# Second attention: position bias and mask carried as extra rows of queries and keys, one product per step, keys laid out once

## The edit

- **Bias and mask as rows.** Partitions are cut into four groups of 32 (`HEAD_ROWS`), one for each key head: 16 rows of head dims, then three more, of which the queries hold slope, slope x position and 1 and the keys hold position, -1 and the mask's -3e38 or 0. The product of queries and keys then holds bias and mask. The mask matmul, `add_alibi`, `sc`, and the load of the whole `alibi` table are gone.
- **Keys once.** `kz` keeps for every batch four blocks of 128 columns, block c with rows only in group c and zeros elsewhere, so one product of 128 rows and 512 columns gives the scores of four heads, one of each key head. POOL's `block_keys` is gone. Constant rows and zeros are written once for all batches (`bias_rows`: two 128x2048 instructions on DVE, two on ACT), and the mask's row is copied into `kz` by four DMAs after that; `take_k` writes 16 rows of each group, two groups on DVE and two on ACT.
- **Queries wider.** `project_q` makes four tiles of 128 padded rows instead of two: 24 matmuls instead of 12. Key projection goes from 12 to 6. The query copy with its scale and rows is one DVE instruction of 128x512, `take_q`, in place of ACT's of 128x256.
- **Order.** `find_top` reads PSUM and comes first in DVE's step, after `take_q` at c = 2. `score` waits for `exp_done` of step n - 2, since the exponents read the scores from PSUM. The values' copy moves to ACT. The small weights are loaded in six DMAs instead of four and split through views, and POOL first clears the padded weights.

```diff
-        qt = m.sb("l1_qt", [P, 2, 2, S], F32)
-        kt = m.sb("l1_kt", [P, B, 2, S], F32)
-        kblock = m.sb("l1_kblock", [P, 2, 2, 8, S], F32)
+        qx = m.sb("l1_qx", [P, 2, QPK, S], F32)
+        kz = m.sb("l1_kz", [P, B, G1, S], F32)
...
             def project_q(b):
                 reach(pe, s["q_ready"], b)
                 pe.wait_ge(x_low, b + 1)
-                project(b, bq, wq, xT).then_inc(s["q_projected"], 1)
+                for j in range(QPK):
+                    done = project(b, bq[:, j, :], lambda c, k: wq[c][:, k, j], xT)
+                done.then_inc(s["q_projected"], 1)
...
-                if c % 2 == 0:
-                    pe.wait_ge(s["kblock_ready"], b * 2 + c // 2 + 1)
-                reach(pe, s["sc_ready"], n - 1)
-                nc.tensor.matmul(bS[c % 2][:].rearrange("p a b -> p (a b)"), qt[:, u, c // 2, :],
-                                 kblock[:, u, c // 2, 4 * (c % 2):4 * (c % 2) + 4, :].rearrange("p a b -> p (a b)"),
-                                 start=True, stop=False)
-
-                neg = r["maskneg"][0:1, b, :].unsqueeze(1).broadcast_to([1, 4, S])
-                nc.tensor.matmul(bS[c % 2][:], r["ones16"][0:1, :], neg, start=False, stop=True).then_inc(s["scored"], 1)
+                reach(pe, s["exp_done"], n - 1)
+                nc.tensor.matmul(bS[c % 2][:].rearrange("p g s -> p (g s)"), qx[:, u, c, :],
+                                 kz[:, b, :, :].rearrange("p g s -> p (g s)"), start=True, stop=True).then_inc(s["scored"], 1)
...
+            def bias_rows():
+                act.wait_ge(s["number_ready"], 1)
+                act.wait_ge(s["minus_ready"], 1)
+                for c in (2, 3):
+                    nc.scalar.activation(kz[:, :, c, :], number[:].unsqueeze(1).broadcast_to([P, B, S]), ACT.Identity,
+                                         scale=ident[:, c * HEAD_ROWS + DH1:c * HEAD_ROWS + DH1 + 1],
+                                         bias=minus[:, c:c + 1]).then_inc(s["k_rows_ready"], 1)
...
             def take_k(b):
                 act.wait_ge(s["k_projected"], b + 1)
-                nc.scalar.activation(kt[:, b], bS[b % 2][:, 0:2, :], ACT.Copy, scale=1.0 / WS).then_inc(s["k_ready"], 1)
+                for c in (2, 3):
+                    rows = slice(c * HEAD_ROWS, c * HEAD_ROWS + DH1)
+                    done = nc.scalar.activation(kz[rows, b, c, :], bS[b % 2][rows, 0, :], ACT.Copy, scale=1.0 / WS)
+                done.then_inc(s["k_taken"], 1)
...
+            def bias_rows():
...
+                dve.wait_ge(s["slopes_loaded"], 16)
+                for i in range(2):
+                    done = nc.vector.tensor_tensor(spread[:, i], slopes[:, :, 1].rearrange("p (c j) -> p j c", j=QPK),
+                                                   in_head[:, first + i, :].unsqueeze(1).broadcast_to([P, QPK, G1]), ALU.mult)
+                then(done)
+                then(nc.vector.tensor_reduce(row_slope[:].rearrange("p i j -> p (i j)"),
+                                             spread[:].rearrange("p i j c -> p (i j) c"), AX, ALU.add))
+                then(nc.vector.tensor_scalar(row_slope[:, 0, :], row_slope[:, 0, :], is_one[:], None, ALU.add))
...
+                for c in (0, 1):
+                    nc.vector.tensor_scalar(kz[:, :, c, :], number[:].unsqueeze(1).broadcast_to([P, B, S]),
+                                            in_head[:, first, c].unsqueeze(1), minus[:, c:c + 1], ALU.mult,
+                                            ALU.add).then_inc(s["k_rows_ready"], 1)
+                for j in range(QPK):
+                    done = nc.vector.tensor_scalar(q_rows[:, j, :], number[:], row_slope[:, 1, j:j + 1], row_slope[:, 0, j:j + 1],
+                                                   ALU.mult, ALU.add)
...
+            def take_q(b, u):
+                reach(dve, s["scored"], n_of(b, -NCH))
+                dve.wait_ge(s["q_projected"], b + 1)
+                nc.vector.scalar_tensor_tensor(out=qx[:, u], in0=bq[:], scalar=SCALE / WS, in1=q_rows[:],
+                                               op0=ALU.mult, op1=ALU.add).then_inc(s["q_ready"], 1)
...
-                nc.vector.tensor_reduce(ntop[:, t, :], sc[:, t], AX, ALU.max, negate=True).then_inc(s["ntop_ready"], 1)
+                nc.vector.tensor_reduce(ntop[:, t, :], bS[t][:], AX, ALU.max, negate=True).then_inc(s["ntop_ready"], 1)
...
+            sp.dma_start(slopes[:], r["slopes_in"]).then_inc(s["slopes_loaded"], 16)
             load_back(1)
+            sp.wait_ge(mask_ready, 1)
+            sp.wait_ge(s["k_rows_ready"], G1)
+            for c in range(G1):
+                at = c * HEAD_ROWS + DH1 + 2
+                sp.dma_start(kz[at:at + 1, :, c, :], r["maskneg"][:]).then_inc(s["k_masked"], 16)
...
+            r["slopes_in"] = t["alibi"][0:1, :, 0:2].broadcast_to([P, H1, 2])
```

More of the change, by code:

```diff
@@ L29 @@
 H1, G1, DH1 = 16, 4, 16
+QPK = H1 // G1
+HEAD_ROWS = 32
 CH = 4
@@ L1625, in attention1 @@
         back = m.sb("l1_back", [P, 2, K0, D], F32)
-        small_stage = m.sb("l1_small_stage", [P, sum(src.shape[-1] for src, _, _ in small)], F32)
+        small_stage = m.sb("l1_small_stage", [P, sum(src.shape[-1] for src, _, _, _ in small)], F32)
         mask = m.sb("l1_mask", [1, B * S], U8)
@@ L1831, in step @@
                     router.act_logits(act, 0, bx[:])
-                if ahead and c == 2:
-                    take_q(b + 1, 1 - u)
                 if live(2):
@@ new lines, in take_k @@
+            def take_k(b):
+                dve.wait_ge(s["k_projected"], b + 1)
+                for c in (0, 1):
+                    rows = slice(c * HEAD_ROWS, c * HEAD_ROWS + DH1)
+                    done = nc.vector.tensor_scalar(kz[rows, b, c, :], bS[b % 2][rows, 0, :], 1.0 / WS, None, ALU.mult)
+                done.then_inc(s["k_ready"], 1)
+            def take_q(b, u):
[3 more added lines that the diff above has]
+                                               op0=ALU.mult, op1=ALU.add).then_inc(s["q_ready"], 1)
@@ L1915, in step @@
                     take_moments(b + 2, u)
+                if ahead and c == 2:
+                    take_q(b + 1, 1 - u)
                 if live(0):
-                    add_alibi(b, c)
+                    find_top(b, c)
                 if ahead and c == 0:
@@ L1960, in step @@
                     router.dve_take_shares(dve, 0, bx[:])
+            bias_rows()
             at = 0
-            for q, (src, high, low) in enumerate(small):
+            for q, (src, view, high, low) in enumerate(small):
                 n = src.shape[-1]
@@ L1966, in _ @@
                 dve.wait_ge(small_high, q + 1)
-                nc.vector.scalar_tensor_tensor(out=low, in0=small_stage[:, at:at + n], scalar=WS, in1=high, op0=ALU.mult,
-                                               op1=ALU.subtract).then_inc(small_low, 1)
+                w = view(small_stage[:, at:at + n])
+                parts = [(low, w, high)] if len(w.shape) < 4 else [(low[:, c], w[:, c], high[:, c]) for c in range(G1)]
+                for to, full, most in parts:
+                    done = nc.vector.scalar_tensor_tensor(out=to, in0=full, scalar=WS, in1=most, op0=ALU.mult, op1=ALU.subtract)
+                done.then_inc(small_low, 1)
                 at += n
@@ L1988, in _ @@
             for n in range(8, 12):
-                take_v(n)
+                take_k(n)
             norm_x(1, 1)
             for n in range(12, B):
-                take_v(n)
+                take_k(n)
+                if n == 13:
+                    take_q(0, 0)
             dve.wait_ge(later_loaded, 16 * len(later))
@@ L2057, in _ @@
             at = 0
-            for src, _, _ in small:
+            for src, _, _, _ in small:
                 n = src.shape[-1]
```

136 lines of the change are left out of this document (72 added, 64 removed).

## What the kernel has to compute

```python
# b = batch, s = query position, t = key position, h = query head, g = h // 4 = its key head
xn = normalise(x)                                # rows of x
q  = xn  @ Wq                                    # (16, 128, 16 heads, 16)
k  = ctx @ Wk ; v = ctx @ Wv                     # (16, 128, 4 heads, 16)
sc = q[b,s,h] . k[b,t,g] / 4 + slope[h] * (t - s) + (0 where mask[b,t] else -3e38)
p  = softmax(sc, over t)
x += tanh(gate) * (concat_h(p @ v[g]) @ Wo)
```

## Where the time went without the edit

| what | before |
|---|---|
| median of three runs | 1672.87 us |
| profiled execution | 1672.83 us |
| its span, first to last instruction | 1671.1 us |
| PE, DVE, ACT, POOL busy | 89%, 76%, 62%, 50% |
| second attention, from its first load to the next stage's first matmul | 1188.4 to 1433.4 us |
| of it, before the first key projection | 1188.4 to 1197.0 us |
| key and value projections | 1197.0 to 1216.1 us |
| pipeline and its end | 1216.1 to 1433.4 us |

### Its profile

One profiled execution on the slowest core, in us unless ns is written; L12 is line 12 of the kernel. 1 busy time (PEld: TensorE's weight loads), 2 busy tenths in 40 slices (PEclk: granted clock), 3 DMA queues, 4 the chain that ended last, 5 costly groups with the idle time before them and its releaser, 6 DMA issues. The chain is left out here.

```text
span 1671.1 us, 39908 instructions
## 1 busy us (share of the span) xinstructions
PE 1492.4 (89%) x11666; PEld 1158.1 (69%) x11666; DVE 1275.9 (76%) x4644; ACT 1041.1 (62%) x3249; POOL 830.2 (50%) x1256
## 2 busy tenths in 40 slices
PE   0589999999999999999948869999599999999998
PEld 0478889888898888889834436777456666555554
DVE  5589999999999999999858545666378887565564
ACT  5578887788888887888733435555266777233322
POOL 0666666666666666766512773444466564000000
PEclk9999999999999999999969989999799999799999
DMA  7494300000000000000011643443322110000000
GB/s 304 154 232 105 76 0 0 0 0 0 0 0 0 0 0 0 0 0 1 2 68 49 208 149 117 126 127 120 137 62 69 61 61 9 1 12 2 14 13 14
DMA packets 75235, 95.69 MB, mean 57 GB/s; under 512 B 32139, under 2 KB 60299, under 8 KB 73607
## 3 DMA queue, kind: packets, MB, share of 16 engines
q1 hardware_dynamic: 68278, 75.53, 15.6%
q0 software_dynamic: 6864, 19.01, 3.1%
HBM read 62.74 MB, written 40.43 MB: 62 GB/s over the span
## 5 line engine op out<-in xcount | busy, mean ns | idle before, releaser
L665 ACT ACTIVATE prob<-bS,ntop 128x128 f32<-128x128 f32 x512 | 186.7, 420 | 4.1 <-DVE ntop L474 4.0
L569 POOL TENSOR_TENSOR rs<-ve,half 128x6 f32<-128x6 f32 x128 | 178.0, 1390 | 0.0
L649 ACT COPY pT<-bP 128x512 f32<-128x512 f32 x128 | 75.7, 591 | 144.1 <-PE bP L331 144.1
L577 POOL TENSOR_SCALAR kv<-kv,rs,nb 128x128 f32<-128x128 f32 x256 | 151.5, 598 | 27.5 <-POOL nb L572 27.5
L451 DVE SCALAR_TENSOR_TENSOR qn<-qn,mv,rs 128x128 f32<-128x128 f32 x512 | 155.5, 364 | 6.4 <-POOL rs L569 4.8
L322 PE MATMUL bS<-kT,qT 128*128 128x128 f32 x1024 | 138.2, 278 | 10.7 <-ACT prob L665 10.7
L298 PE MATMUL bq<-w,xq 128*128 128x256 f16 x1024 | 133.9, 274 | 6.5 <-DVE xq L423 6.5
L636 ACT ACTIVATE qT<-bqT,vecs 128x256 f32<-128x256 f32 x256 | 134.8, 595 | 3.4 <-PE bqT L282 3.3
L322 PEld LDWEIGHTS bS<-kT,qT 128*128 128x128 f32 x1024 | 126.1, 194 | 13.9 <-issue 12.6
L1819 ACT ACTIVATE l_prob<-l_sc,l_ntop 128x128 f32<-128x128 f32 x256 | 99.6, 391 | 55.0 <-DVE l_ntop L1874 53.7
L665 ACT ACTIVATION_READ_ACCUMULATOR prob<-bS,ntop 128x1 f32 x512 | 133.4, 261 | 0.0
(11 more groups left out here) (313 smaller groups left out, 4315.4 us busy)
## 6 DMA issues: line engine op xcount, KB each, us to landing
f_xblk<-by_slot SPq DMA_DIRECT2D x79, 132.0 KB, 2.1
by_slot<-zeros SPq DMA_DIRECT2D x1, 10112.0 KB, 35.6
l_back<-by_pick SPq DMA_DIRECT2D x16, 512.0 KB, 3.5
f_wstage<-by_expert SPq DMA_DIRECT2D x16, 480.0 KB, 3.5
l_piece<-in_f_w SPq DMA_DIRECT2D x16, 312.0 KB, 2.8
wo_stage<-in_wproj SPq DMA_DIRECT2D x8, 512.0 KB, 4.3
by_expert<-in_f_w SPq DMA_DIRECT2D x18, 128.0 KB, 2.8
x<-in_x SPq DMA_DIRECT2D x1, 2048.0 KB, 7.7
```

The lines of the kernel that those rows point to most:

```text
L569: nc.gpsimd.tensor_tensor(rs[:, t, :], ve[:], r["half"][:, 0:6], ALU.pow).then_inc(rs_ready, 1)
L577: done = nc.gpsimd.tensor_scalar(key, key, rs[:, t, 4 + j:5 + j], nb[:, t, j:j + 1], ALU.mult, ALU.add)
L665: done = nc.scalar.activation(prob[:, t, h, :], bS[:, h, :], ACT.Exp, bias=ntop[:, t, h:h + 1], accum_out=total[:, t, h:h + 1])
```

## Timing with the edit

Change in run time: -0.84%.

The changed kernel takes 1658.89 us (median of 5 runs, 1656.23 to 1661.67), against 1672.97 us for the kernel before in the same comparison (1669.72 to 1674.21): a ratio of 0.9916, 95% interval 0.99 to 0.9933. The profiled execution took 1658.89 us with a span of 1657.2 us, 13.9 us less than the span before. That is in part luck: the mask product was worth some 10 us more than forecast, and the opening, the wait for `norm_x` and the start of the stage together took about 8 us of that back.

A forecast was written before the change was run, and what follows sets the result against it. PE's own instruction order was taken to set the pipeline's pace, with loads, DVE and ACT deciding the opening. Pipeline and end -13.0 us plus opening +2.9 gave -10.1 from 1672.8: 1662.7 us, 8-in-10 range 1656.5 to 1671.

The forecast's parts named there:

- Mask product gone: Pipeline, PE: 64 mask products at 0.32 us each go, -20.5 us; bounds 13.6 and 24.6 us.
- Wider queries: Pipeline, PE: 12 more matmuls in each of 15 query projections at 0.67 us, +10.0 us; bounds 9 to 11.
- `norm_x`: -1.5 forecast: Pipeline, DVE: `norm_x` comes earlier, so most of PE's 2.0 us of waits for it go, -1.5 us; bounds 0 and -2.
- Bank held longer: Pipeline: `score` waits for exponents of n - 2; a chain of about 4.3 us fits in 5.3 us, cost 0.
- End: Behind the last score: the chain loses mask product (0.32) and `add_alibi` (0.69), -1.0 us; 0 if the router's work ends later.
- The opening: Stage start to first score: PE starts 7.3 us later, projections are shorter, first score +2.9 us; bounds -1 and +9.
- a quicker projection phase: Opening, first key projection to first score: 19.1 us become 14.4 if PE decides; by ACT's copies it ends at 1218.8.
- The lower bound of the chain: Opening, slopes' load through low halves to PE's first matmul: at least +3.5 us, with slopes landed at 1194.1.
- the 9 that would have eaten the gain: Rival, opening: its new chain costs its bound of +9 us, time 1668.8 us, within 0.3%; chance 0.16.
- the mask was dearer, not cheaper: Rival, pipeline: the mask product saves only its columns, 0.21 us each, and `norm_x` stays late, 1671.6 us; chance 0.08.
- the bank had 1.5 us to spare: Rival, pipeline: `score` waits for `exp_done` because the scores' bank is late; slower, near 1682 us; chance 0.07.
- the rival with a free opening: Rival, opening: it costs nothing (-1 us), so the time is 1658.8 us; chance 0.07.

The follow-up runs named there:

- e2: Changed kernel with a one-row bf16 product of 512 columns put back behind each score, adding zeros: 1680.06 us, ratio 1.0043 to the kernel before.
- e3: Changed kernel with the same added product of zeros as e2, but 128 rows high: 1666.91 us, ratio 0.9969 to the kernel before.
- e5: Changed kernel with `norm_x` moved ahead of `find_top` at c = 3: 1651.19 us, ratio 0.9859 to the kernel before.
- e9: e5 with 12 matmuls instead of 24 in each query projection, half of the contraction left out: 1645.47 us, ratio 0.981 to the kernel before.
- e7: Changed kernel with half the matmuls in each query projection, half of the contraction left out: 1653.73 us, ratio 0.9894 to the kernel before.
- e1: Kernel before with only its mask product left out: 1677.46 us, ratio 1.0022 to the kernel before.
- e8: e1 with `norm_x` moved ahead of `add_alibi` at c = 3: 1660.44 us, ratio 0.9918 to the kernel before.
- e4: Kernel before with each POOL `kblock` instruction building one head instead of eight from batch 2 on: 1676.28 us, ratio 1.0024 to the kernel before.
- e12: e5 with slopes loaded first, key copies not waiting for mask rows, ACT's constant rows ahead of its small-weights wait: 1646.61 us, ratio 0.9852 to the kernel before.

## Review

### Why the prediction held, and where it did not

**Mask product gone: -20.5 forecast, about -30 shown; the step that failed.** The prediction said "start to start is what the next instruction sees". It is not all: the product also lengthened its neighbours on both sides, by 0.10 and 0.05 us. 64 x 0.47 = 30.1 us, outside even its upper bound of 24.6. e2 and e3 show that 0.25 of the 0.47 belong to the one-row form. The loop's lengths give 22.4 us for it (e2 less the changed kernel). Of the difference of 7.7 us, 5.0 are what the wait for `norm_x` costs the changed kernel and a longer step hides (e5); batch against batch of e5 it is 1.90 us, the full 4 x 0.47.

**Wider queries: +10.0.** Right, by the record (1.34 us) and by e9 (0.82 us a batch). But in the changed kernel taking it away brings no shorter loop (e7): 7.0 us of it come back as waits for `norm_x`, 3.4 as lower clock.

**`norm_x`: -1.5 forecast, +1.9 shown.** From before's 25.79 us for two batches, less 8 x 0.47, plus 2 x 0.67, 23.37 us were due; it took 23.62, 0.25 more for each pair, 1.9 in all. The prediction named a place, "still behind `find_top`", but misread it: before, `norm_x` was ahead of the top and behind `add_alibi`; the change put the top in `add_alibi`'s place. It bounded the price at zero by the waits before. With a shorter step of PE an instruction that starts about as late is later against its user, and beside `split_piece` it also takes 0.65 us instead of 0.48. That POOL's work can be on PE's path this way is in no term of the prediction. Loop in sum: -30.1 + 10.0 + 1.9 = -18.2, measured -18.0; as the last term is what one pair of batches left over, this checks little more than that the batches are alike.

**Bank held longer: 0.** Right. The chain took 3.5 us of 5.06, and PE never waited for exponents.

**End: -1.0 forecast, -3.1 shown.** The unforeseen part goes with the clock. The windows of the end, the kernel before first (1416.5 to 1433.4), then the changed one (1405.6 to 1419.4):

```profile
1416.50:1433.40 16.90, 13.64 (x87) 10.66 (x86) 9.63 (x40) 5.71 (x24) 0.00 (x0) 0.67 0.00 1
```

```profile
1405.60:1419.40 13.80, 10.45 (x86) 8.19 (x84) 8.34 (x38) 5.09 (x21) 0.00 (x0) 0.84 0.00 1
```

Nearly the same instructions of PE, 87 and 86, are 13.64 us of work at 0.67 and 10.45 at 0.84; the low level begins near 1422 us before, behind a wait of 0.54 us for exponents that the changed kernel does not have, and near 1415 after, in the last third of the end. That the wait brought it was not tried.

**The opening: +2.9 forecast, +5.7 shown.** PE started 1203.7 - 1189.8 = 13.9 us into the stage, against 8.6: +5.3, where the prediction had +7.3 (from a start that it took as unchanged). The slopes were used 7.5 us into the stage (forecast 8.4), the two constant rows on DVE took 2.6 us (forecast 3.7), the rest of the chain 3.8 (3.8). A constant row is 1.34 us, near the 1.23 that the Trainium skill gives (VectorE: DVE Perf Modes, The perf-mode tier table): in this term the page was nearer than the rows of smaller shapes. The prediction then gave back 4.4 us to a quicker projection phase, and that did not come: 19.5 us instead of 14.4 by PE or 14.5 by ACT. PE has 84 matmuls fewer there, but the granted clock is 0.75 over the phase instead of 0.91 (at the low level for some 9 us instead of 3), DVE is busy 15.6 of its 19.5 us, and PE waits 2.6 us for DVE's copies of keys. All kernels that start these projections with the constant rows done need 19.3 to 19.8 us for them, whatever came before. The sum priced ACT's copies and left DVE, whose copies PE waited for, "just inside"; that is the step that failed here. Which of the two, clock or DVE, would set the time alone was not separated. The lower bound of the chain, +3.5, should have been +4.6 by its own slopes at 1194.1.

**Why the change is faster at all** is not in the prediction. It takes for granted that PE, relieved, stays fed at 2.4 GHz. e1 shows that removing the product alone brings nothing: `norm_x` is then late, and the clock falls. The relief of DVE, ACT and POOL, called worth 0 directly, is worth about 20 us together once the product is gone and `norm_x` comes first (e5 against e8). How much of that is `add_alibi` is not shown, as no run put it back. POOL's `kblock` is worth nothing while the product is there (e4); without the product it was not tried. Of the rivals, none came true: the opening cost 5.7 us, under the 9 that would have eaten the gain; the mask was dearer, not cheaper; the bank had 1.5 us to spare. That 1658.89 us is just the time of the rival with a free opening (1658.8) is an accident. The range's lower end, 1656.5, does not follow from its own words: a free opening and the mask at its record's price give 1658.8 - 4.1 = 1654.7; the measured time is inside either way.

### What to carry to other kernels

Price an instruction on a full engine by the distance between its two neighbours, not by its own record or its start-to-start gap: a one-row product cost half as much again as its gap showed, and a full-height product of the same columns less than half. When the bounding engine gets a shorter step, look again at each producer that was just in time, and move small instructions with an early user ahead of large ones: here `norm_x` ahead of a top was worth 5 us, and 20 us of the loop in the kernel where the waits had gone with a lower clock. When an instruction is late, look at its length too, and at what another engine runs beside it: in e7 `norm_x` started in time and took 1.3 us instead of 0.5. An engine's relief that is "worth nothing by itself" can be the condition for another's; test the relief alone before crediting it.

### What the runs showed of the hardware

- A one-row bf16 product of 512 columns between 128-row products costs PE 0.47 us at 2.4 GHz, the same with 128 rows 0.22 us (e2, e3).
- Waits in the loop and the clock: with 1.0 us of `norm_x` waits in 159 us (the changed kernel) the granted clock stayed 1.00; with 13 waits of up to 1.4 us, 11.2 us in all (e1), it stood at the lower level for some 48 of 210 us. In e4 and e9 it fell behind single waits of 1.4 us and in e7 behind one of 0.8, while a wait of 1.47 us in e8 was followed by no fall.
- DVE held beside POOL: `norm_x` (128x256) takes 0.48 us with POOL idle and up to 1.58 beside `split_piece`; where it is longer, it ends some 0.27 us behind POOL's instruction (0.63 to 0.68 us in the changed kernel, 1.30 to 1.34 in e7). Two 4-column instructions on DVE ended at 1191.67, with the two memsets on POOL (1.84 us), and in e12 after 0.93 us, with the first of them. Four `q_rows` took 2.69 us beside a one-partition `tensor_scalar` of 1.89 us on POOL (e12), 1.11 us without one. No run took POOL's instruction away by itself.
- A copy of 16 rows by 128 columns from PSUM takes 0.28 us on DVE and 0.27 on ACT (the changed kernel's `take_k`), more than the 0.221 of a copy of 128x64 on DVE: the fewer rows did not make it shorter.
- The load of the slopes, 2048 pieces of 8 bytes, was used 3.6 us after its issue in the changed kernel and 2.9 in e12; SP's next issue behind it took 2.11 and 1.07 us instead of 0.3 to 0.4.
